# Picking rows by eight classes of node blocks and a masked sum, in a graph layer on one Trainium2 core

## Chip, core and metric

One core of one Trainium2 chip runs the whole program. The metric is the device time of one execution in microseconds, and the runs are compared by their medians. The engines are TensorE (PE; its weight loads are listed as PEld), VectorE (DVE), ScalarE (ACT), GpSimd (POOL) and SyncE (SP); the queues on which SP and ACT issue transfers are listed as SPq and ACTq.

## What is computed

A graph has 6250 nodes with 64 features and 200000 edges, sorted by target node. The reference, cut to its core:

```python
features = x[src]                                       # 200000 rows, any order
Y = relu(concat([features, edge_attr], 1) @ M_W.T + M_b)  # one message of 64 per edge
Z = segment_sum(Y, dst)                                 # 6250 x 64
H = relu(concat([x, Z], 1) @ U_W.T + U_b)
out = layernorm(x + H)                                  # over the 64 features
```

## The kernel before

The node part of the message is worked out once for every node: `Y[node] = x[node] @ M_W[:, :64].T + M_b`, 49 blocks of 128 nodes, kept in SBUF as `Y` and stored to DRAM as `Y_rows`. The edges run in 195 chunks of 1024 and a tail; a chunk is 8 tiles of 128 edges. For each edge the row `Y[src]` has to come to the partition of that edge. From chunk 5 (`X`) on, four ways do this side by side:

- POOL gathers most tiles from `Y_rows`, one indirect transfer for a tile (`gather`, L433). It may run 6 chunks ahead (`G`).
- SP fetches tile 6 of every ninth chunk row by row, 16 rows with each chunk's edge loads (`load_rows`, L395 to L399, in 20 chunks from 19 to 190). The same queue, in program order, loads the edge features of every chunk (`load_edges`, L359 and L360), 4 chunks ahead at most: the load of chunk c waits until PE has turned the edges of chunk c - 4 (`transpose_edges`, L1011).
- ACT does the same for 15 chunks (`load_slow`, L595).
- PE picks 267 tiles, one or two in each chunk (`picked_tiles`). `Y` lies in SBUF as three bf16 thirds whose sum is the fp32 value (`Y_parts`). For one tile DVE builds 49 one-hot matrices of 128 x 128 (`compare_src`, L818: source minus partition against the first node of each block), PE multiplies each by its block's three thirds, 49 matmuls of 192 columns into one PSUM bank (`pick`, L1046), and DVE adds the three thirds into `gathered` (`sum_pick`, L780). The sources reach all partitions by a broadcast transfer (`spread_src`, L495); ACT subtracts the partition's number (`match_src`, L568) and DVE copies the result to PSUM (`copy_match`, L808).

PE's order in chunk c: `add_edges(c)`, the windows of c - 1 (the segment sum, L1053), `transpose_edges(c+1)`, the picks of c + 1. DVE's order: `sum_pick` of c, `compare` (one-hot of the targets, L771), `add_rows(c)` (adds `gathered` to the edge part in PSUM, L802, waiting for all four sources), then `copy_match` and `compare_src` of c + 2. ACT's: `match_src(c+2)`, `spread_src(c+4)`, `copy_edges_T(c+1)` (L554), `rectify(c)` (L574), and its own row fetches. In chunks 0 and 1 ACT also makes the middle thirds and `block_start` (L528), and DVE the last thirds (L746). All orders are written out by hand with semaphores. After the last chunk the update and the layer norm run.

Of the kernel before, what the change touches and what calls it, by code (L numbers as in the profile page):

```python
# [6 lines left out]
def gnn_residual_layernorm_kernel(  # L7
# [11 lines left out]
    fp32 = mybir.dt.float32  # L19
    bf16 = mybir.dt.bfloat16  # L20
    i32 = mybir.dt.int32
    i16 = mybir.dt.int16
# [45 lines left out]
    def picked_tiles(c):  # L68
        if not X <= c < NC:
            return []  # L70
        return [TILES - 2, TILES - 1] if c % 3 == 0 or c % 18 == 17 or c % 54 == 5 else [TILES - 1]


# [4 lines left out]
    row_chunks = [c for c in range(2 * ROWS_EVERY + 1, NC, ROWS_EVERY) if ROWS_TILE not in picked_tiles(c)]  # L78
    row_steps = {row_chunks[t] - s: (t, P - s * ROWS_AT_ONCE - ROWS_AT_ONCE)
                 for t in range(len(row_chunks)) for s in range(-(-P // ROWS_AT_ONCE))}  # L80
    assert ROWS_EVERY * ROWS_AT_ONCE >= P and len(row_chunks) == len(range(2 * ROWS_EVERY + 1, NC, ROWS_EVERY))
# [9 lines left out]
    assert not any(c in row_chunks or ROWS_TILE in picked_tiles(c) for c in slow_chunks)  # L91
# [34 lines left out]
    src_chunks = src[0:NC * CHUNK].rearrange("(c a n) -> c a n", a=1, n=CHUNK)  # L126
# [5 lines left out]
    with ctx:  # L132
# [6 lines left out]
        Y_rows = nc.dram_tensor("Y_rows", [N, D], fp32, kind="Internal").ap()  # L139
        Y_blocks = Y_rows[0:NFULL * W, :].rearrange("(b p) d -> p b d", p=W)  # L140

        def sem(name):
# [18 lines left out]
        onehot_src = [sb(f"onehot_src{u}", [P, NW, P], bf16) for u in range(SLOTS)]  # L161
        src_spread = [sb(f"src_spread{u}", [P, 2 * P], i32) for u in range(SLOTS)]
        match = [sb(f"match{u}", [P, 2 * P], i16) for u in range(2)]
# [6 lines left out]
        sq = onehot_src[0][:, :, :].rearrange("p b e -> p (b e)").bitcast(fp32).rearrange("p (b d) -> p b d", d=D)  # L170
        Y_parts = sb("Y_parts", [P, NW, 3 * D], bf16)
        block_start = sb("block_start", [P, NW, P], i16)
        node_i = sb("node_i", [P, 1], i32)
        minus_node = sb("minus_node", [P, 1])
# [4 lines left out]
        block_start_i = sb("block_start_i", [P, NW], i32)  # L179
# [17 lines left out]
        src_rows = [onehot_src[1][:, 8 * h:8 * h + 16, :].rearrange("p b e -> p (b e)").bitcast(i32)  # L197
                    for h in (0, 2)]
        dst_rows = [XZ[:, h * CHUNK:(h + 1) * CHUNK].bitcast(i32) for h in range(2)]
        src_float = [onehot_src[0][:, 16 * h:16 * h + 16, :].rearrange("p b e -> p (b e)").bitcast(fp32)  # L200
# [274 lines left out]
        def _(act):  # L475
# [12 lines left out]

            def spread_src(c):

                q, j = c - X, picked_tiles(c)[0]
                if q >= SLOTS:

                    act.wait_ge(s_match, q - SLOTS + 1)
# [661 lines left out]
```

## Time and profile before

| What | Value |
|---|---|
| three runs | 1632.71, 1638.05, 1638.44 us; median 1638.05 us |
| span of the profiled execution | 1628.8 us, 9.25 us below that median |
| PE, DVE, ACT, POOL busy | 96%, 89%, 21%, 74% of the span |
| granted TensorE clock, mean | 0.995 of full speed |

The profiled execution is one of its own: what lies around its span is not on the page, and all sums below start from its span. Issue of transfers by SP and ACT is not in the busy times, so SP has none at all: its queue is read from the timeline.

### The profile page before, as it was taken

Reading aid. Unit: us, or ns where it says so; the run is one execution under the profiler, and the core shown is the slowest. Engines: PE = TensorE matmul, PEld = TensorE weight load, DVE = VectorE, ACT = ScalarE, POOL = GpSimd, SP = SyncE. Lnnn points to the kernel's source line nnn. Section 1 sums busy time; section 2 is a strip of 40 time slices with the busy share of each in tenths; the row PEclk is TensorE's granted clock in tenths of the full one; section 3 lists DMA queues with packets and bytes.
Section 4 is the critical chain, followed back from the end, with each engine's and each line's share of the span. In section 5 each row is a group of like instructions: output and inputs, shape, how many; then the busy total and the mean of one; then the engine's idle time right before and its main releaser. Section 6 shows DMA issues by size and latency. Waiting matters only on the chain.

```text
span 1628.8 us, 58067 instructions
## 1 busy us (share of the span) xinstructions
PE 1559.3 (96%) x18908; PEld 1505.1 (92%) x18908; DVE 1447.0 (89%) x1615; ACT 345.9 (21%) x667; POOL 1204.6 (74%) x1283
## 2 busy tenths in 40 slices
PE   5799999999999999999999999999999999999997
PEld 5699999999999999999999999998998999999996
DVE  6889899999988998899989889898989889899995
ACT  4431112121211122221111211121121211121211
POOL 6777777777777777777777777777777777777762
PEclk9999999999999999999999999999999999999999
DMA  8333333333333333333333333333333333333332
GB/s 185 71 66 71 72 76 71 73 73 71 75 74 72 73 68 78 73 76 73 71 73 75 73 75 72 75 72 71 71 75 67 80 66 80 71 76 71 74 66 42
DMA packets 178743, 121.64 MB, mean 75 GB/s; under 512 B 108362, under 2 KB 157246, under 8 KB 178436
## 3 DMA queue, kind: packets, MB, share of 16 engines
q0 software_dynamic: 40352, 41.38, 14.8%
q1 hardware_dynamic: 105766, 56.86, 13.5%
q10 hardware_dynamic: 32318, 19.63, 5.2%
q8 instruction: 152, 2.49, 0.6%
q14 instruction: 155, 1.27, 0.3%
HBM read 114.54 MB, written 3.20 MB: 72 GB/s over the span
## 4 chain that ended last, share of the span: by engine, by line
PE 55%; SPq 20%; issue 14%; DVE 7%; ACTq 2%; ACT 1%; DVEq 0%; DMA 0%; POOL 0%
PE p_pick L1046 39%; SPq L399 13%; PE p_messages L1029 6%; PE p_messages L1053 4%; DVE onehot_src L818 4%; PE p_edges_T L1011 4%; SPq L395 3%; SPq L360 2%; ACTq L595 1%; SPq L359 1%; DVE gathered L780 0%; DVE p_dve L808 0%; DMA row_tile<-Y_rows 0%; PE p_bc L1060 0%; ACT block_start L528 0%
## 5 line engine op out<-in xcount | busy, mean ns | idle before, releaser
L433 POOL DMA_INDIRECT gathered<-Y_rows,src_all x1218 | 1149.3, 944 | 371.6 <-issue 368.6
L1046 PE MATMUL p_pick<-Y_parts,onehot_src 128*128 128x192 bf16 x13083 | 1113.6, 246 | 22.1 <-DVE gathered L780 17.6
L1046 PEld LDWEIGHTS p_pick<-Y_parts,onehot_src 128*128 128x128 bf16 x13083 | 1086.3, 98 | 28.9 <-DVE gathered L780 20.6
L818 DVE TENSOR_TENSOR onehot_src<-p_dve,block_start 128x6272 bf16<-128x6272 int16 x267 | 907.0, 3421 | 6.6
L568 ACT ACTIVATE match<-src_spread,minus_node 128x128 int16<-128x128 int32 (+1 forms) x190 | 84.4, 444 | 870.1 <-issue 870.0
L1029 PE MATMUL p_messages<-w_edges,edges_T 128*128 128x128 f32 x1564 | 212.4, 279 | 6.7 <-ACT edges_T L554 6.7
L1029 PEld LDWEIGHTS p_messages<-w_edges,edges_T 128*128 128x128 f32 x1564 | 190.0, 192 | 8.8 <-issue 6.1
L771 DVE SCALAR_TENSOR_TENSOR onehot<-p_dve,base,dst_all 128x576 f32<-128x576 f32 x195 | 157.4, 807 | 0.1
L554 ACT COPY edges_T<-p_edges_T 128x512 f32<-128x512 f32 x196 | 114.5, 584 | 186.7 <-PE p_edges_T L1011 180.1
L574 ACT ACTIVATE messages<-p_messages 128x512 f32<-128x512 f32 x196 | 117.2, 598 | 170.1 <-DVE p_messages L802 145.4
L1053 PE MATMUL p_messages<-onehot,messages 128*64 128x72 f32 x3126 | 141.6, 233 | 2.6 <-ACT messages L574 2.6
L1011 PE MATMUL p_edges_T<-ident,edges 128*128 128x128 f32 x782 | 128.7, 287 | 13.4 <-DMA edges<-in_edge_attr_dram 10.8
L802 DVE TENSOR_TENSOR p_messages<-p_messages,gathered 128x512 f32<-128x512 f32 x191 | 133.3, 698 | 6.6 <-DMA gathered<-Y_rows,src_all 0.4
L1053 PEld LDWEIGHTS p_messages<-onehot,messages 128*64 128x64 f32 x3126 | 112.5, 137 | 26.4 <-ACT messages L574 2.8
L780 DVE TENSOR_REDUCE gathered<-p_pick 128x64 f32<-128x192 f32 x267 | 90.6, 349 | 44.0 <-PE p_pick L1046 41.8
L1011 PEld LDWEIGHTS p_edges_T<-ident,edges 128*128 128x128 f32 x782 | 82.2, 141 | 29.4 <-DMA edges<-in_edge_attr_dram 12.2
L823 DVE TENSOR_TENSOR XZ<-XZ,p_messages 64x72 f32 x196 | 44.2, 225 | 60.0 <-PE p_messages L1053 51.5
L808 DVE TENSOR_SCALAR p_dve<-match 128x64 int32<-128x64 int32 (+1 forms) x190 | 48.4, 255 | 30.2 <-ACT match L568 23.4
L826 DVE TENSOR_TENSOR XZ<-XZ,p_messages 64x72 f32 x196 | 45.7, 233 | 6.1
L433 POOL DMA_INDIRECT gathered<-in_x_dram,src_first x40 | 39.8, 995 | 15.2 <-issue 11.9
L463 POOL TENSOR_TENSOR Y<-Y,mean 128x512 f32<-128x512 f32 (+1 forms) x7 | 6.5, 935 | 30.2 <-DVE mean L895 30.2
L943 PE MATMUL p_pick<-ident,onehot_src 128*128 128x128 f32 (+1 forms) x32 | 7.0, 386 | 6.5 <-DVE dst_all L685 3.6
(130 smaller groups left out, 206.7 us busy)
## 6 DMA issues: line engine op xcount, KB each, us to landing
row_tile<-Y_rows SPq DMA_DIRECT2D x2560, 0.2 KB
edges<-in_edge_attr_dram SPq DMA_DIRECT2D x190, 192.0 KB
slow_tile<-Y_rows ACTq DMA_DIRECT2D x1920, 0.2 KB
gathered<-Y_rows,src_all POOLq DMA_INDIRECT x1218
edges<-in_edge_attr_dram SPq DMA_DIRECT2D x191, 64.0 KB
src_spread<-in_src_dram ACTq DMA_DIRECT2D x77, 128.0 KB
src_spread<-in_src_dram ACTq DMA_DIRECT2D x113, 64.0 KB
Y_rows<-Y SPq DMA_DIRECT2D x6, 256.0 KB
```

What stands on the lines that cost most here:

```text
L399: sp.dma_start(row_tile[t % 2][r:r + 1, :], Y_rows[bass.ds(end, 1), :]).then_inc(s_rows_landed[t % 2], 16)
L433: nc.gpsimd.indirect_dma_start(out=gathered[c % G][0:parts, j * D:(j + 1) * D], out_offset=None, in_=table, in_offset=bass.IndirectOffsetO ...
L554: nc.scalar.copy(edges_T[c % SLOTS][:, 0:pairs * P], p_edges_T[:, 0:pairs * P]).then_inc(s_edges_T_copied, 1)
L574: nc.scalar.activation(messages[c % SLOTS][:, 0:pairs * P], p_messages[c % SLOTS][:, 0:pairs * P], ACT.Relu).then_inc(s_messages, 1)
L771: nc.vector.scalar_tensor_tensor(out=onehot[c % SLOTS][:, 0:tiles, :], in0=count_b[:, 0:tiles, :], scalar=start, in1=nodes.unsqueeze(2).to ...
L780: nc.vector.tensor_reduce(gathered[c % G][:, j * D:(j + 1) * D], p_pick[k % 2][:, 0:3 * D].rearrange("p (t d) -> p d t", d=D), AX.X, ALU.a ...
L802: nc.vector.tensor_tensor(sums, sums, gathered[c % G][:, 0:cols], ALU.add).then_inc(s_rows_added, 1)
L818: nc.vector.tensor_tensor(onehot_src[k % SLOTS][:, :, :], sources.unsqueeze(1).to_broadcast([P, NW, P]), block_start[:, :, :], ALU.is_equa ...
L1011: last = nc.tensor.transpose(p_edges_T[:, q * P:(q + 1) * P], edges[u][:, q * P:(q + 1) * P], ident[:, :])
L1029: last = nc.tensor.matmul(p_messages[u][:, q * P:(q + 1) * P], edges_T[u][:, q * P:(q + 1) * P], w_edges[:, :], start=(q == 0), stop=(c >= ...
L1046: last = nc.tensor.matmul(p_pick[k % 2][:, 0:3 * D], onehot_src[k % SLOTS][:, b, :], Y_parts[:, b, :], start=(b == 0), stop=(b == NW - 1))
L1053: last = nc.tensor.matmul(p_windows[u][j % 2], messages[u][:, j * D:(j + 1) * D], onehot[u][:, j, :], start=(j < 2), stop=(j >= tiles - 2))
```

## The change

The block of a source is split into a class (its low three bits) and a layer (the rest, 0 to 6). Nodes whose blocks are 8 apart share a class, so one one-hot matrix of a class fits seven blocks, and the pick delivers seven candidate rows for each edge, of which DVE keeps one by a mask and a sum. The thirds move from columns to the outermost dimension of `Y_parts`, and PE adds them in PSUM. The same 267 tiles are picked; POOL's, SP's and ACT's shares of the rows are the same.

```diff
-                for b in range(NW):
-                    last = nc.tensor.matmul(p_pick[k % 2][:, 0:3 * D], onehot_src[k % SLOTS][:, b, :],
-                                            Y_parts[:, b, :], start=(b == 0), stop=(b == NW - 1))
+                for r in range(CLASSES):
+                    blocks = -(-(NW - r) // CLASSES)
+                    for part in range(3):
+                        last = nc.tensor.matmul(p_pick[k % 2][:, 0:blocks * D], onehot_src[k % SRC_SLOTS][:, r, :],
+                                                Y_parts[:, part, r:NW:CLASSES, :], start=(r == 0 and part == 0),
+                                                stop=(r == CLASSES - 1 and part == 2))
```

On DVE the comparison shrinks to 8 x 128 columns of int32 codes against class starts in PSUM; the sum becomes mask and sum; a mask for each chunk is new:

```diff
-                nc.vector.tensor_tensor(onehot_src[k % SLOTS][:, :, :],
-                                        sources.unsqueeze(1).to_broadcast([P, NW, P]),
-                                        block_start[:, :, :], ALU.is_equal).then_inc(s_onehot_src, 1)
+                nc.vector.tensor_tensor(onehot_src[k % SRC_SLOTS][:, :, :],
+                                        sources.unsqueeze(1).to_broadcast([P, CLASSES, P]),
+                                        p_class_node.unsqueeze(2).to_broadcast([P, CLASSES, P]),
+                                        ALU.is_equal).then_inc(s_onehot_src, 1)
-                nc.vector.tensor_reduce(
-                    gathered[c % G][:, j * D:(j + 1) * D],
-                    p_pick[k % 2][:, 0:3 * D].rearrange("p (t d) -> p d t", d=D), AX.X, ALU.add
-                ).then_inc(s_pick_summed, 1)
+                # layers(c), once for each chunk with picks
+                nc.vector.tensor_tensor(layer_mask[c % 2][:, 0:n, :],
+                                        src_layer[:, c, CODED - n:CODED].unsqueeze(2).to_broadcast([P, n, LAYERS]),
+                                        p_layer.unsqueeze(1).to_broadcast([P, n, LAYERS]),
+                                        ALU.is_equal).then_inc(s_layer_mask, 1)
+                # mask_pick(k): frees the PSUM bank
+                nc.vector.tensor_tensor(masked[k % 2][:, :, :],
+                                        p_pick[k % 2][:, 0:LAYERS * D].rearrange("p (b d) -> p b d", d=D),
+                                        layer_mask[c % 2][:, t, :].unsqueeze(2).to_broadcast([P, LAYERS, D]),
+                                        ALU.mult).then_inc(s_masked, 1)
+                # sum_pick(k)
+                nc.vector.tensor_reduce(gathered[c % G][:, j * D:(j + 1) * D],
+                                        masked[k % 2][:, :, :].rearrange("p b d -> p d b"), AX.X, ALU.add
+                                        ).then_inc(s_pick_summed, 1)
```

Around it: `match_src` (ACT) and `copy_match` (DVE) go, as do `block_start` and its two ACT copies. At the start DVE takes the low 10 bits of the sources of tiles 6 and 7 (`src_codes`, two operations of 256 columns) and, after the clearing of `XZ`, their layers (`src_layer`, 390 columns). ACT stores the codes to DRAM (two transfers), and `spread_src` broadcasts from there instead of from `src`, with 4 buffers instead of 3; the first three broadcasts move from the head of ACT's queue to behind the last `copy_high`. DVE's order in a chunk becomes: masks of the picks, `compare`, sums of the picks, window, `add_rows`, `layers(c+1)`, `compare_src` of c + 2. PE's wait before reusing a pick's bank is now for the mask (`s_masked`) and no longer for the sum. The square of the layer norm and the index staging get a buffer of their own (`stage`).

## Rows read from the trace of the kernel before

**Rows 1.** The page: the span, and the busy time of each engine.
```profile
span 1628.8 us, 58067 instructions
PE 1559.3 (96%) x18908; PEld 1505.1 (92%) x18908; DVE 1447.0 (89%) x1615; ACT 345.9 (21%) x667; POOL 1204.6 (74%) x1283
```
**Rows 2.** Waits of POOL: engine, line, what it waited for; total us, times, longest.
```profile
POOL gathered L433 <- DVE p_messages L802: 3.0, 10, 0.3
```
**Rows 3.** Timeline (start us, us, engine, line): first and last full gather, last full add.
```profile
57.34 0.94 POOL L433 DMA_INDIRECT gathered<-Y_rows,src_all  x1 [0.30 <-issue]
...
1577.02 0.94 POOL L433 DMA_INDIRECT gathered<-Y_rows,src_all  x1 [0.30 <-issue]
...
1595.84 0.70 DVE L802 TENSOR_TENSOR p_messages<-p_messages,gathered 128x512 f32<-128x512 f32 x1
```
**Rows 4.** Waits of SP's queue, whole span, then 30 to 110 us.
```profile
SPq L359 <- PE p_edges_T L1011: 52.8, 14, 13.2
...
SPq L359 <- PE p_edges_T L1011: 51.3, 8, 13.2
```
**Rows 5.** Timeline of SP's queue: edges of chunk 12, and of 191 behind the last row batch.
```profile
95.23 0.33 SPq L359 DMA_DIRECT2D edges<-in_edge_attr_dram  x1
...
1561.68 0.36 SPq L359 DMA_DIRECT2D edges<-in_edge_attr_dram  x1
```
**Rows 6.** Waits of PE and of DVE on transfers, whole span.
```profile
PE p_edges_T L1011 <- DMA edges<-in_edge_attr_dram: 10.8, 8, 2.7
...
DVE p_messages L802 <- DMA gathered<-Y_rows,src_all: 0.4, 1, 0.4
```
**Rows 7.** Groups by line: count, busy us, mean ns, idle before.
```profile
L1046 PE MATMUL p_pick<-Y_parts,onehot_src 128*128 128x192 bf16 x13083 | 1113.6, 246 | 22.1 <-DVE gathered L780 17.6
...
L818 DVE TENSOR_TENSOR onehot_src<-p_dve,block_start 128x6272 bf16<-128x6272 int16 x267 | 907.0, 3421 | 6.6
...
L780 DVE TENSOR_REDUCE gathered<-p_pick 128x64 f32<-128x192 f32 x267 | 90.6, 349 | 44.0 <-PE p_pick L1046 41.8
...
L808 DVE TENSOR_SCALAR p_dve<-match 128x64 int32<-128x64 int32 (+1 forms) x190 | 48.4, 255 | 30.2 <-ACT match L568 23.4
```
**Rows 8.** Timeline: two matmuls of 512 columns; groups: one of them, two weight loads.
```profile
1601.89 0.59 PE L1101 MATMUL p_pick<-u_parts,ones_parts 3*128 3x512 bf16 x2
...
L968 PEld LDWEIGHTS p_messages<-ident,xb 128*128 128x128 f32 x24 | 3.9, 184 | 0.4 <-issue 0.4
...
L943 PEld LDWEIGHTS p_pick<-ident,onehot_src 128*128 128x128 f32 x16 | 3.2, 226 | 2.4 <-ACT onehot_src L508 2.4
...
L1101 PE MATMUL p_pick<-u_parts,ones_parts 3*128 3x512 bf16 x4 | 1.2, 374 | 0.0
```
**Rows 9.** Groups by line with their shapes: DVE operations of 512 and 576 columns.
```profile
L771 DVE SCALAR_TENSOR_TENSOR onehot<-p_dve,base,dst_all 128x576 f32<-128x576 f32 x195 | 157.4, 807 | 0.1
L802 DVE TENSOR_TENSOR p_messages<-p_messages,gathered 128x512 f32<-128x512 f32 x190 | 132.9, 699 | 6.6 <-DMA gathered<-Y_rows,src_all 0.4 <-issue 0.3
...
L894 DVE TENSOR_REDUCE total<-Y 128x8 f32<-128x512 f32 x6 | 4.1, 686 | 0.2
```
**Rows 10.** Timeline of the start: first one-hot matrices, first two pairs of picks.
```profile
60.98 6.76 DVE L818 TENSOR_TENSOR onehot_src<-p_dve,block_start 128x6272 bf16<-128x6272 int16 x2
...
64.56 8.25 PE L1046 MATMUL p_pick<-Y_parts,onehot_src 128*128 128x192 bf16 x98 [0.77 <-DVE onehot_src L818]
...
77.16 9.69 PE L1046 MATMUL p_pick<-Y_parts,onehot_src 128*128 128x192 bf16 x98 [2.20 <-DVE gathered L780]
```
**Rows 11.** Timeline: two DVE operations and the gathers that ran beside them.
```profile
13.36 1.18 DVE L690 TENSOR_REDUCE least<-XZ 128x1 f32<-128x1024 int32 x1
...
14.27 0.94 POOL L433 DMA_INDIRECT gathered<-in_x_dram,src_first  x1 [0.31 <-issue]
...
47.60 1.76 DVE L746 TENSOR_TENSOR Y_parts<-onehot_src,Y_parts 128x1536 bf16<-128x1536 f32 x1 [2.02 <-ACT Y_parts L539]
...
48.34 1.83 POOL L433 DMA_INDIRECT gathered<-in_x_dram,src_first  x1 [0.30 <-issue]
```

More of the change, by code:

```diff
@@ L66, in gnn_residual_layernorm_kernel @@
     assert 0 < TP and TT <= TILES and 0 < NB < P
[L68 to L71, printed above, removed]
+    CLASSES = 8
+    CLASS_NODES = CLASSES * W
+    LAYERS = -(-NW // CLASSES)
+    SRC_SLOTS = 4
+    SPREADS = 4
+    CODED = TILES - RT
     ROWS_TILE = TILES - 2
@@ L77, in gnn_residual_layernorm_kernel @@
     ROWS_AT_ONCE = 16
-    row_chunks = [c for c in range(2 * ROWS_EVERY + 1, NC, ROWS_EVERY) if ROWS_TILE not in picked_tiles(c)]
+    row_chunks = list(range(2 * ROWS_EVERY + 1, NC, ROWS_EVERY))
     row_steps = {row_chunks[t] - s: (t, P - s * ROWS_AT_ONCE - ROWS_AT_ONCE)
                  for t in range(len(row_chunks)) for s in range(-(-P // ROWS_AT_ONCE))}
-    assert ROWS_EVERY * ROWS_AT_ONCE >= P and len(row_chunks) == len(range(2 * ROWS_EVERY + 1, NC, ROWS_EVERY))
+    assert ROWS_EVERY * ROWS_AT_ONCE >= P
     SLOW_EVERY = 12
@@ L90, in gnn_residual_layernorm_kernel, with picked_tiles @@
     assert SLOW_STEPS + 1 <= SLOW_EVERY
-    assert not any(c in row_chunks or ROWS_TILE in picked_tiles(c) for c in slow_chunks)
+    assert not any(c in row_chunks for c in slow_chunks)
+    def picked_tiles(c):
+        if not X <= c < NC:
+            return []
+        return [TILES - 2, TILES - 1] if c % 3 == 0 or c % 18 == 17 or c % 54 == 5 else [TILES - 1]
+    assert not any(ROWS_TILE in picked_tiles(c) for c in row_chunks + slow_chunks)
     def gathered_tiles(c):
@@ L139, in gnn_residual_layernorm_kernel @@
         Y_rows = nc.dram_tensor("Y_rows", [N, D], fp32, kind="Internal").ap()
+        codes = nc.dram_tensor("codes", [NC, CODED * P], i32, kind="Internal").ap()
         Y_blocks = Y_rows[0:NFULL * W, :].rearrange("(b p) d -> p b d", p=W)
@@ L235, in gnn_residual_layernorm_kernel @@
         p_count = p_dve[:, 0:WIN]
[L236 removed]
+        p_class_node = p_dve[:, P:P + CLASSES]
+        p_layer = p_dve[:, 0:LAYERS]
         p_windows = [[p_messages[u][h0 * D:(h0 + 1) * D, 0:WIN] for h0 in range(2)] for u in range(SLOTS)]
@@ L549, in _ @@
                 copy_high(g)
+            act.wait_ge(s_codes_stored, 2 * 16)
+            for c in range(X, X + SPREADS - 1):
+                spread_src(c)
             def copy_edges_T(c):
@@ L759, in _ @@
             nc.vector.memset(XZ[D:P, :], 0.0)
+            dve.wait_ge(s_index_even, 2)
+            link(nc.vector.tensor_scalar(src_layer[:, :, :], src_all[:, :, RT:TILES], CLASS_NODES.bit_length() - 1,
+                                         None, ALU.logical_shift_right))
             dve.wait_ge(s_base_copied, 1)
@@ L857, in chunks @@
                     for k in picks_of[c]:
+                        mask_pick(k)
+                    if narrow:
+                        compare(c, base[:, c:c + 1])
+                    for k in picks_of[c]:
                         sum_pick(k)
                     if narrow:
-                        compare(c, base[:, c:c + 1])
                         if c > 0:
```

135 lines of the change are left out of this document (63 added, 72 removed).

## The prediction, made before the changed kernel ran

> **What bounds the kernel now.** I read the page first, then the waits of each engine, then the timelines of the two queues that the page does not count as busy. By the busy times PE is the bound, with DVE close behind [rows 1], and both are what the change relieves. The waits say something else.
>
> POOL hardly ever waited for another engine: 3.0 us in all [rows 2]. From its first gather of `Y_rows` at 57.34 to the last of a full chunk at 1577.02 it ran one gather after the other, 0.94 us and 0.30 us of issue each [rows 3]: 1217 steps in 1519.68 us, 1.249 us each. So POOL is full, whatever PE and DVE do. Its lead over DVE's add is not large: I counted the gathers of each chunk (8 tiles less the picked, SP's and ACT's) and set the end of each chunk's last gather against the start of its add. The lead falls to 3 us near chunk 49, where DVE once waited 0.4 us for a gather to land [rows 6], and is 18.7 us at the last full chunk, whose add starts at 1595.84 [rows 3].
>
> SP's queue waited 52.8 us for PE, but 51.3 of these before 110 us [rows 4]. Once its row batches have begun, behind the edges of chunk 12 at 95.23, it is blocked for 1.5 us in all until the last batch is out at 1561.68 [rows 5]: 1466.5 us of issue for 179 chunks, 8.19 us a chunk. Of a row chunk the last rows must land before its add, and PE has waited for SP's edges 10.8 us [rows 6]. So SP too runs at its own pace from 95 us on, and the end hangs on **when SP's rows begin**. PE and DVE run in step with both queues, with small slack.
>
> **The change, part by part.**
>
> *PE's picks.* Before, the 98 matmuls of a pair of picks take 8.25 us [rows 10], of which one alone is 0.246 [rows 7]: (8.25 - 0.246) / 97 = 82.5 ns for 192 columns, that is 80.0 ns at the 2.4 GHz granted and 2.5 more. Two matmuls of 512 columns take 0.59, one alone 0.374 [rows 8]: 216 ns, or 213.3 and 2.7. So a long matmul streams at the same rate. The new pick has 3 matmuls of 448 and 21 of 384 columns: 9408 columns, just the 49 x 192 of before. It takes 9408 / 2.4 = 3.92 us and 24 x 2.5 ns, 3.98 us, against 49 x 82.5 = 4.04: 0.06 us less, 16 us over 267 picks. The 25 weight loads saved were hidden under the streams.
> What the trace does not show is a moving operand of seven runs of 64 columns, 1 KB apart; all moving operands there are dense. From below, the columns themselves exclude anything under 3.92 us. From above, the nearest row is a weight load: most loads of L943 take every sixth element and last 226 ns, those of L968 are dense and last 184 [rows 8], 23% more; at that the pick would take 4.97 us. I take 3.98: within a run of 64 the elements lie side by side, as in the dense rows.
>
> *DVE.* Away go 3.42 and 0.35 us a pick and 0.255 us a chunk [rows 7], 1046 us in all. In come for each pick: a comparison of 1024 columns, 0.807 + 448 / 0.96 ns = 1.27 us by the 576-column row, which like it reads PSUM; a mask of 448 columns, 0.699 less 64 columns = 0.63; a sum of 448, 0.686 less 64 columns = 0.62 [rows 9]. The layer mask of 7 or 14 columns is between 0 and the 0.255 of the small copy [rows 7]; I take 0.2. That is 2.52 x 267 + 0.2 x 190 = 711 us, so DVE falls by some 335 us to about 1110. The new wait is that of the sum for the mask, on the same engine, and I cost it at nothing beyond the two durations. The second mask of a pair waits for PE's second pick, as the second sum did; behind it are queued `compare`, two sums, a small window add and `add_rows`, 0.63 + 0.81 + 1.24 + 0.70 us and the small one, and then ACT's `rectify`, some 4.3 us in all. PE wants the result after its edge matmuls, windows, turns, at least one pick of 4 us and the next edge matmuls, so about 2 us of cover are left; without it that would show chunk by chunk.
>
> *ACT.* `match` goes, off the path. The broadcast of c + 4 now waits for DVE's comparison of c, made two chunks before, so ACT's copies, its row fetches and `rectify`, queued behind it, do not stand. The store of the codes is issued while ACT waits for PE at the start: nothing.
>
> *The start,* on which SP's first batch hangs. `src_layer` puts about 0.5 us on DVE ahead of chunk 0 (between 0 and the 0.69 of a 512-column operation [rows 9]). The two `block_start` copies leave ACT's queue in chunks 0 and 1, which gives this back and a little more. The first pair of one-hot matrices took DVE 6.76 us from 60.98 on, and the first picks began at 64.56 after a wait of 0.77 us for them; two of the new size take 2.5 us, so this wait goes, and with the 0.6 us that I put down to ACT's freed queue the picks begin 1.4 us earlier. The second pair waited 2.20 us and took 9.69 instead of 8.25 [rows 10], both because DVE was still comparing when it should have freed the banks: 3.6 us. With five picks at 0.06 us the edges of chunk 8 are turned 4.9 to 5.3 us earlier, and as much earlier SP loads chunk 12 and begins its rows. I take 5.0.
>
> *The sum.* SP begins 5.0 us earlier and keeps its pace; of its 1.5 us of waits for PE most go, say 1.4. After its last batch PE has five picks left, 0.3 us, and one small stall. In all 6.8 us: span 1628.8 - 6.8 = 1622.0. The median of the runs is 9.25 above the span, so 1631. In the middle, near chunk 49, POOL holds the adds where they were, since its start does not move, but SP, with four chunks of edges ahead, does not feel that.
>
> *A row and a rule on POOL.* A gather beside DVE's subtraction of two SBUF operands took 1.83 us instead of 0.94, one beside a sum over a single SBUF operand 0.94 [rows 11]. The new comparison and the masks have one operand in PSUM, the new sum is of the second kind: by these rows POOL's 1.249 us stay. The Trainium skill goes further: "SBUF — State Buffer", section "Who interferes with whom", says that a `tensor_scalar` with its operands in SBUF can take the pair of ports that DVE shares with GpSimd, and that the other then stands for the whole instruction. That speaks against the three new operations of this kind at the start (two for the codes, one for the layers): as an estimate by that page POOL begins up to 1 us later, and by the rows it begins at 57.34 as before. The forecast is the same by both, since the end hangs on SP; no row here shows a long `tensor_scalar` beside a gather.
>
> **The rivals.**
>
> *First, PE was the bound after all:* the relief goes through, 16 us of picks and the 17.6 us that PE waited for sums [rows 7]. For it: PE is busy 96%. Against it: the waits of both queues. POOL's own end allows at most 18.7 - 3 = 15.7 us, so 1638 - 16 = 1622.
>
> *Second, nothing reaches the end:* POOL, whose start is fixed, holds the adds near chunk 49, and what SP wins is lost in longer issue. 1637.
>
> *Third, slower:* the strided moving operand costs PE time. PE's slack in the loop is about its waits, 17.6 us for sums and 10.8 for edges [rows 6, 7], 28 us or 0.11 a pick, so from a pick of 4.15 us on PE sets the end. At 4.97 us 0.93 x 267 = 248 us are added, less 28: 1638 + 220 = 1858. For it: no such row. Against it: the run of 64.
>
> *Fourth, slower:* the sum over SBUF holds up POOL. At its full 0.62 us a pick that is 166 us, less POOL's slack of 16: 1788; at a tenth of that nothing shows. The gather beside a sum [rows 11] speaks against it.
>
> *The change does not do what it says:* DVE's new operations are longer. It keeps 1110 - 711 = 399 us of other work and was idle for 182; at half as long again (1067) it would fill 1648, at 1.7 times (1209) the span would be 1790.
>
> **How the numbers follow.** Forecast 68%, first rival 12%, second 10%, third 5%, fourth 3%, last 2%. The predicted time is the forecast's, 1631. Its own width is some 8 us either way: 2 us for the start, the spread of the runs (5.7 us between lowest and highest), and SP's issue, whose batches now and then are longer. The range from 1619 to 1642 takes in the first two rivals and leaves out the slower ones. A measurement of this kernel can tell about 0.5%, 8.2 us, from no change. The forecast lies just inside that: of its 68% I give 28 to faster and 40 to the same. With the first rival faster has 0.40, with the second the same has 0.50, and slower has 0.10.
>
> **What would show it.** L1046 should have 6408 matmuls and 4.0 us for a pick; L818's successor 1.2 to 1.3 us; DVE near 1110 us busy, PE some 15 us less. The edges of chunk 12 should be loaded near 90 us and the last row batch be out near 1555; POOL should still hardly wait and end its last full chunk near 1578, PE should wait more for edges and DVE more for gathers. If picks take over 4.15 us, or a gather is longer than 0.94 beside the new sums, the forecast is wrong; so too if SP's pace from chunk 12 on is not 8.19 us.

## The result, and the profile after

The changed kernel took 1614.34 us (median of four runs, 1612.21 to 1616.04), against 1638.24 us of the kernel before measured with it (four runs, 1632.71 to 1644.37): a ratio of 0.986, with an interval from 0.983 to 0.989. Forecast were 1631 us and a range from 1619 to 1642, so the time lies 4.7 us below the range. The profiled execution took 1616.04 us with a span of 1614.1, which is 14.7 us under the span of before [rows 1]. The medians are 23.9 us apart: the profiled execution of before was a quick one, and what follows accounts for the 14.7 us between the two traces, not for the rest.

From the page of the changed kernel: the span, the busy times, and the shares of the chain that ended last by engine.

```profile
span 1614.1 us, 44797 instructions
PE 1543.2 (96%) x12233; PEld 1060.0 (66%) x12233; DVE 1128.7 (70%) x1885; ACT 263.0 (16%) x475; POOL 1204.4 (75%) x1282
...
POOL 41%; issue 20%; SPq 19%; PE 16%; DVE 3%; DMA 1%; ACT 1%; ACTq 0%; DVEq 0%
```

PE is 16 us less busy and DVE 318 us; POOL has what it had. The chain of before was mostly PE:

```profile
PE 55%; SPq 20%; issue 14%; DVE 7%; ACTq 2%; ACT 1%; DVEq 0%; DMA 0%; POOL 0%
```

Now POOL and SP's queue carry it. The groups of the changed steps, from the page (busy us, mean ns, idle before), answer to [rows 7] and [rows 9]:

```profile
L1062 PE MATMUL p_pick<-Y_parts,onehot_src 128*128 128x384 bf16 (+1 forms) x6408 | 1100.2, 331 | 0.4 <-DVE masked L790 0.4
...
L830 DVE TENSOR_TENSOR onehot_src<-src_spread,p_dve 128x1024 bf16<-128x1024 int32 x267 | 317.5, 1213 | 0.0
L790 DVE TENSOR_TENSOR masked<-p_pick,layer_mask 128x448 f32<-128x448 f32 x267 | 164.4, 620 | 209.4 <-PE p_pick L1062 208.3
...
L799 DVE TENSOR_REDUCE gathered<-masked 128x64 f32<-128x448 f32 x267 | 238.0, 915 | 0.0
...
L779 DVE TENSOR_TENSOR layer_mask<-src_layer,p_dve 128x7 f32<-128x7 int32 (+1 forms) x190 | 31.3, 165 | 5.9
```

Only the sum is far from its forecast: 915 ns instead of 620. Next the waits (engine, line, what for: total us, times, longest), one answer each for POOL, DVE and PE, which answer to [rows 2] and [rows 6]:

```profile
POOL gathered L437 <- DVE p_messages L820: 1.2, 4, 0.3
...
DVE p_messages L820 <- DMA gathered<-Y_rows,src_all: 220.0, 102, 5.2
DVE masked L790 <- PE p_pick L1062: 208.3, 140, 4.5
...
PE p_edges_T L1025 <- DMA edges<-in_edge_attr_dram: 15.0, 15, 3.1
```

DVE now waits 220.0 us for POOL's gathers, where it had waited 0.4: the additions have caught up with POOL. The timelines of POOL, DVE and SP's queue (start us, us), answering to [rows 3] and [rows 5], say when:

```profile
57.79 0.95 POOL L437 DMA_INDIRECT gathered<-Y_rows,src_all  x1 [0.30 <-issue]
...
1577.61 0.94 POOL L437 DMA_INDIRECT gathered<-Y_rows,src_all  x1 [0.30 <-issue]
...
1581.76 0.70 DVE L820 TENSOR_TENSOR p_messages<-p_messages,gathered 128x512 f32<-128x512 f32 x1
...
90.84 0.33 SPq L364 DMA_DIRECT2D edges<-in_edge_attr_dram  x1
...
1548.53 0.36 SPq L364 DMA_DIRECT2D edges<-in_edge_attr_dram  x1
```

POOL's pace is unchanged, (1577.61 - 57.79) / 1217 = 1.249 us a gather. The last full addition starts 14.1 us earlier than before, 3.2 us behind the end of the last gather instead of 17.9. SP loads the edges of chunk 12 4.4 us earlier, and those of chunk 191 13.2 us earlier: the stretch between them, which the prediction left at its pace, shrank from 1466.5 to 1457.7 us.

### The profile page after: what moved, and what is told of

Read it like the earlier page. It is cut to its first block, busy times and chain, and to the rows that moved or that the text cites. A ratio compares the mean times of both kernels' runs of the same rounds, so it can differ in the third digit from the quotient of the medians.

```text
span 1614.1 us, 44797 instructions
## 1 busy us (share of the span) xinstructions
PE 1543.2 (96%) x12233; PEld 1060.0 (66%) x12233; DVE 1128.7 (70%) x1885; ACT 263.0 (16%) x475; POOL 1204.4 (75%) x1282
## 3 DMA queue, kind: packets, MB, share of 16 engines
q14 instruction: 155, 1.27, 0.3%
## 4 chain that ended last, share of the span: by engine, by line
POOL 41%; issue 20%; SPq 19%; PE 16%; DVE 3%; DMA 1%; ACT 1%; ACTq 0%; DVEq 0%
POOL gathered L437 40%; SPq L404 13%; PE p_pick L1062 10%; SPq L400 3%; PE p_messages L1043 2%; SPq L365 1%; PE p_messages L1070 1%; PE p_edges_T L1025 1%; SPq L364 1%; DMA edges<-in_edge_attr_dram 1%; DMA u_stage<-in_L_gnn_U_W_dram 0%; PE p_bc L1077 0%; DVE XZ L757 0%; PE p_messages L982 0%; DVE onehot L772 0%
## 5 line engine op out<-in xcount | busy, mean ns | idle before, releaser
L1062 PE MATMUL p_pick<-Y_parts,onehot_src 128*128 128x384 bf16 (+1 forms) x6408 | 1100.2, 331 | 0.4 <-DVE masked L790 0.4
L1062 PEld LDWEIGHTS p_pick<-Y_parts,onehot_src 128*128 128x128 bf16 x6408 | 628.2, 98 | 419.5 <-issue 6.9
L830 DVE TENSOR_TENSOR onehot_src<-src_spread,p_dve 128x1024 bf16<-128x1024 int32 x267 | 317.5, 1213 | 0.0
L790 DVE TENSOR_TENSOR masked<-p_pick,layer_mask 128x448 f32<-128x448 f32 x267 | 164.4, 620 | 209.4 <-PE p_pick L1062 208.3
L799 DVE TENSOR_REDUCE gathered<-masked 128x64 f32<-128x448 f32 x267 | 238.0, 915 | 0.0
L1043 PEld LDWEIGHTS p_messages<-w_edges,edges_T 128*128 128x128 f32 x1564 | 199.5, 192 | 24.7 <-issue 8.5
L1043 PE MATMUL p_messages<-w_edges,edges_T 128*128 128x128 f32 x1564 | 208.5, 277 | 7.1 <-ACT edges_T L561 6.9
L779 DVE TENSOR_TENSOR layer_mask<-src_layer,p_dve 128x7 f32<-128x7 int32 (+1 forms) x190 | 31.3, 165 | 5.9
L957 PE MATMUL p_pick<-ident,stage 128*128 128x128 f32 (+1 forms) x32 | 7.0, 388 | 5.3 <-DVE dst_all L679 3.6
```

Of the source, the lines that this page charges most:

```text
L790: nc.vector.tensor_tensor(masked[k % 2][:, :, :], p_pick[k % 2][:, 0:LAYERS * D].rearrange("p (b d) -> p b d", d=D), layer_mask[c % 2][:, ...
L799: nc.vector.tensor_reduce(gathered[c % G][:, j * D:(j + 1) * D], masked[k % 2][:, :, :].rearrange("p b d -> p d b"), AX.X, ALU.add).then_i ...
L830: nc.vector.tensor_tensor(onehot_src[k % SRC_SLOTS][:, :, :], sources.unsqueeze(1).to_broadcast([P, CLASSES, P]), p_class_node.unsqueeze(2 ...
L1043: last = nc.tensor.matmul(p_messages[u][:, q * P:(q + 1) * P], edges_T[u][:, q * P:(q + 1) * P], w_edges[:, :], start=(q == 0), stop=(c >= ...
L1062: last = nc.tensor.matmul(p_pick[k % 2][:, 0:blocks * D], onehot_src[k % SRC_SLOTS][:, r, :], Y_parts[:, part, r:NW:CLASSES, :], start=(r ...
```

## The experiments

One table carries most of the readings. Its times are read from the timelines of SP's queue and of DVE in the same way as [rows 3, 5]: the edges of chunk 12, the edges behind SP's last row batch (chunk 191), the stretch between them, the summed durations of the 179 second edge loads in that stretch (the strided one of the two, `edge_ones`), the start of the last full addition, and how long it comes behind those last edges. All in us of the profiled execution.

| kernel | span | edges 12 | edges 191 | stretch | second loads | last add | behind |
|---|---|---|---|---|---|---|---|
| before | 1628.8 | 95.2 | 1561.7 | 1466.5 | 97.7 | 1595.8 | 34.1 |
| before, profiled again | 1629.8 | 93.5 | 1562.8 | 1469.3 | 101.6 | 1596.9 | 34.1 |
| before_48_blocks | 1624.0 | 94.2 | 1557.3 | 1463.1 | 94.9 | 1591.1 | 33.8 |
| before_match_earlier | 1624.6 | 93.7 | 1558.5 | 1464.8 | 96.8 | 1591.7 | 33.2 |
| after | 1614.1 | 90.8 | 1548.5 | 1457.7 | 87.2 | 1581.8 | 33.3 |
| after_pe_more | 1612.2 | 89.9 | 1546.3 | 1456.4 | 89.1 | 1579.8 | 33.5 |
| after_dve_more | 1609.7 | 89.5 | 1542.6 | 1453.1 | 85.0 | 1580.0 | 37.4 |
| after_spread_from_src | 1612.0 | 91.6 | 1544.9 | 1453.3 | 85.0 | 1582.3 | 37.4 |
| after_scalar_more | 1614.0 | 91.2 | 1548.3 | 1457.1 | 88.5 | 1581.6 | 33.3 |
| after_dve_pe_more | 1615.0 | 89.8 | 1548.8 | 1458.9 | 88.0 | 1582.5 | 33.7 |
| after_dve_pe_match_more | 1615.6 | 91.3 | 1549.5 | 1458.3 | 89.5 | 1583.2 | 33.7 |
| after_wide_16bit_more | 1614.6 | 92.3 | 1548.3 | 1456.0 | 86.5 | 1585.3 | 37.0 |
| after_slow_start | 1617.8 | 96.6 | 1551.7 | 1455.1 | 87.0 | 1585.4 | 33.7 |
| after_all_back | 1619.0 | 96.5 | 1552.2 | 1455.7 | 87.6 | 1586.6 | 34.4 |
| after_all_back_sum_bank | 1626.4 | 99.0 | 1554.0 | 1455.0 | 87.1 | 1594.0 | 40.0 |

Without its second loads the stretch is 1367.3 to 1370.9 us in all fifteen rows: SP's pace differs mostly by these loads. The kernel before, profiled again (median 1635.09 us, 1.002, interval 1.000 to 1.005), agrees: its rows began 1.7 us earlier, the stretch was 2.8 us longer, the span 1.0 us longer.

### Is it the work that the change saves?

after_pe_more runs one more matmul of 192 columns with every pick, so that PE has back what the change saves it; after_dve_more makes every comparison twice.

```diff
                 last.then_inc(s_picked, 1)
+                keep_clock(1)
```

> The changed kernel with one matmul of 192 columns more behind each pick, written to an unused bank: PE's pick goes back to 4.06 us, slightly above the 4.04 of before, while DVE keeps its lighter work. If POOL alone sets the time of the changed kernel and PE has slack (its waits there add to some 42 us): within 3 us of it, ratio to the kernel before 0.985 to 0.989. If PE's saving made the gain: 16 to 22 us longer, ratio 0.996 to 1.0.

```diff
+                nc.vector.tensor_tensor(extra[:, :, :], sources.unsqueeze(1).to_broadcast([P, CLASSES, P]),
+                                        p_class_node.unsqueeze(2).to_broadcast([P, CLASSES, P]),
+                                        ALU.is_equal).then_inc(s_extra, 1)
```

> The changed kernel with each comparison of sources made a second time, into a spare buffer: 1.21 us more of DVE for each pick, 324 us in all, so DVE is about as busy as before (some 1450 us), while PE's picks stay at 3.98 us and the start keeps its shorter one-hot matrices. Theory D (what let the adds follow POOL is DVE's relief): DVE falls behind POOL again and the time goes back by 10 us or more, ratio 0.993 to 1.0. Theory S (only SP's earlier start and quicker issue count): within 4 us of the changed kernel, ratio 0.985 to 0.990.

Medians 1614.14 us (0.989, interval 0.986 to 0.992) and 1613.52 us (0.991, 0.988 to 0.995): neither cost is missed when it comes back alone. Then both at once:

> The changed kernel with both costs put back at once: one more matmul of 192 columns per pick (TensorE 4.06 us per pick, as before) and each comparison twice (VectorE 1.2 us more per pick, so about 1450 us busy, as before). Theory: either alone left GpSimd as the bound because SP's rows were also issued sooner; with both back the pick and VectorE hold each other up again, the additions fall behind the Y gathers by 5 us and more near the end, and the span is 1618 to 1626. Rival one: what freed the changed kernel is not these two costs but the picks being ready further ahead (comparison and sum are two separate steps with buffers between them); then GpSimd still sets the end, the additions follow each gather by under 4 us, and the span is 1609 to 1615. Rival two: SP's long issues of edge loads come back with the two costs; then the stretch from the edges of chunk 12 to those after the last row batch is 1463 us or more instead of 1453 to 1458, and the span is 1622 or more.

Measured: 1617.26 us (0.990, 0.986 to 0.994), span 1615.0. The page's busy times, then two waits of DVE:

```profile
PE 1566.2 (97%) x12500; PEld 1075.9 (67%) x12500; DVE 1423.3 (88%) x2152; ACT 265.7 (16%) x475; POOL 1204.1 (75%) x1282
```

```profile
DVE masked L792 <- PE p_pick L1069: 94.8, 55, 3.4
DVE p_messages L822 <- DMA gathered<-Y_rows,src_all: 40.1, 38, 4.2
```

PE and DVE are about as busy as in [rows 1] (PE's weight loads are not: 1075.9 us for 1505.1). The additions follow the gathers by 3.1 to 7.0 us (means over stretches of the chunks); the 7.0 near the end are the lag that was expected, but the span grows by only 0.9 us. So the busy time saved on PE and DVE is not what made the kernel faster, and the expected 1618 to 1626 fell.

### What holds the kernel before?

before_19_rows takes SP's last row batch away (POOL gathers that tile), before_48_blocks leaves one of the 49 blocks out of every pick, and a third kernel does both.

```diff
-    row_chunks = [c for c in range(2 * ROWS_EVERY + 1, NC, ROWS_EVERY) if ROWS_TILE not in picked_tiles(c)]
+    row_chunks = [c for c in range(2 * ROWS_EVERY + 1, NC, ROWS_EVERY) if ROWS_TILE not in picked_tiles(c)][:-1]
...
-                for b in range(NW):
+                for b in range(NW - 1):
```

> The kernel before with SP's last row chunk (190) given to POOL: SP fetches 19 tiles instead of 20 and is done with its rows some 70 us earlier, POOL has one gather more (1.25 us), PE and DVE do the same work. Theory S: the end comes earlier, down to what POOL allows, 18.7 + 1.2 less 3 us of lead: some 10 to 14 us less, ratio 0.991 to 0.994. Theory P: no change within 3 us, ratio 0.998 to 1.002.

> The kernel before with 48 instead of 49 matmuls in each pick; the last block of nodes is left out of the picks. PE's pick falls by 82.5 ns (22 us in all, a little more than the change saved), DVE, SP and POOL do the same work. Theory S: 2 to 4 us less, since SP's queue keeps its pace. Theory P, with PE alone as the bound: 13 to 16 us less, where POOL stops it. Theory P, with DVE as the bound: no change, and PE waits longer for DVE.

> The kernel before with both edits that were run one by one: 19 tiles by SP instead of 20, and 48 matmuls in a pick (the last block of nodes is left out of the picks). Alone they gave 8 us and nothing. If PE is the second bound behind SP, the two together give more than their sum: 12 to 15 us, ratio 0.991 to 0.993, where POOL stops it. If DVE is the second bound: about 8 us as with the rows alone, ratio 0.994 to 0.997.

Medians 1627.05 us (0.995, 0.993 to 0.997), 1636.58 us (1.001, 0.999 to 1.004) and 1619.67 us (0.993, 0.991 to 0.996). A shorter pick by itself gives nothing that can be measured; behind the last edges the addition comes after 33.8 us, as before. Without the last batch SP is done with its rows at 1493.3 us, 68 us sooner. But by then the additions stood 20.5 us behind POOL's gathers (mean of chunks 180 to 194), and PE and DVE won back only some 7 of these, to 13.8 at the last full chunk; with a shorter pick as well it was 10.8 and then 3.3. Against the kernel before measured beside each, the two edits gain 13.6 us together, and 7.2 us and nothing alone. So SP sets the pace to its last batch; behind it comes PE, and PE and DVE, freed of SP, are only a little faster.

### The other parts of the change

The start: in after_slow_start the first four picks' comparisons are made three times.

```diff
+    AGAIN = lambda k: 2 if k < 4 else 0
...
+                for again in range(AGAIN(k)):
+                    nc.vector.tensor_tensor(extra[:, :, :], sources.unsqueeze(1).to_broadcast([P, CLASSES, P]),
```

> The changed kernel with the comparisons of the first four picks made three times (9.7 us more on VectorE, all before SP's first row batch), so that SP begins its rows some 5 us later, as in the kernel before; everything else as changed. Theory, SP has slack now: edges of chunk 12 near 95, the stretch no longer than 1453 to 1458 us, the additions of the first chunks behind but back at GpSimd's pace within 60 chunks, span 1614 to 1618. Rival, the end hangs on when SP begins (the prediction's step): span 1618 to 1621.

Measured: 1619.18 us (0.991, 0.988 to 0.994), span 1617.8. The timelines of SP's queue and of DVE:

```profile
96.61 0.33 SPq L367 DMA_DIRECT2D edges<-in_edge_attr_dram  x1
...
1551.72 0.36 SPq L367 DMA_DIRECT2D edges<-in_edge_attr_dram  x1
...
1585.44 0.70 DVE L824 TENSOR_TENSOR p_messages<-p_messages,gathered 128x512 f32<-128x512 f32 x1
```

SP's rows began 5.8 us later than in the changed kernel; its last batch came out 3.2 us later and the span is 3.7 us longer. By its number the theory that SP has slack holds, at the upper end of its 1614 to 1618; the rival's range began at 1618. But the end did move with SP's start: 3.2 of the 5.8 us came through, and 2.6 went into a stretch that was shorter by as much, so part of the delay was made up.

The match: DVE had waited 23.4 us for ACT's match [rows 7]. before_match_earlier makes it a turn earlier; after_scalar_more gives ACT its time back, and after_dve_pe_match_more its time and the wait, on top of both costs.

```diff
-                if picks_of[c + 2]:
-                    match_src(c + 2)
...
+                if X <= c + 3 < NC:
+                    match_src(c + 3)
                 rectify(c)
```

> The kernel before with one step moved: ScalarE makes the match of a chunk one turn earlier (that of c + 3 ahead of rectify(c), instead of that of c + 2 behind it), so VectorE's copy of it need not wait for ScalarE (23.4 us in 17 waits). Theory, the match's wait is what put the additions behind: those waits go, TensorE's 22 us of waits for VectorE fall by half or more, the lead of the gathers over the additions stays near 8 us to the end, and the span falls by 6 to 10 us, to 1619 to 1623. Rival, the costs and the start count: VectorE waits for TensorE's picks instead, and the span stays 1626 to 1631.

> The changed kernel with an activation of 128 or 256 columns to int16 put back on ScalarE in each of the 190 chunks with picks, where before had its match (444 ns each, 84 us in all), on values that nobody reads. It asks whether SP's shorter stretch (1457.7 us against 1466.5) comes from ScalarE's freed time. Theory: no, ScalarE is under 25% busy either way; the stretch stays 1453 to 1460 us, the span 1610 to 1616. Rival: ScalarE copies the transposed edges later, the edge buffers come free later, SP issues later; the stretch grows to 1463 us or more and the span to 1618 or more.

> The changed kernel with TensorE's and VectorE's costs put back (as in after_dve_pe_more, span 1615.0) and the match's wait too: an activation on ScalarE in the place of the old match, and VectorE's first comparison of a chunk waits for it. Theory, the wait matters: VectorE waits for it 15 to 25 us, TensorE waits for VectorE's masks 10 us or more, span 1619 to 1625. Rival, it does not: span 1613 to 1617.

Medians 1627.6 us (0.997, 0.995 to 0.999), 1616.34 us (0.988, 0.984 to 0.993) and 1618.34 us (0.990, 0.987 to 0.994). On the kernel before the wait for the match went, but PE's wait for sums, expected to fall by half or more, only went from 17.6 us [rows 7] to 15.2:

```profile
PE p_pick L1046 <- DVE gathered L780: 15.2, 12, 2.2
```

The median of before_match_earlier is 5.6 us below that of the kernel before, and its span of 1624.6 us lies between the two expected ranges: on the kernel before, an earlier match is worth a little. On the changed kernel the wait comes back, 21.2 us of it, and the span grows by 0.6 us over that of after_dve_pe_more. There the match is not what the gain hangs on.

All of it together, with costs, match and start put back, and then the bank given back only by the sum, with three one-hot buffers as in the kernel before (the changed kernel has four):

```diff
-                    pe.wait_ge(s_masked, k - 1)
+                    pe.wait_ge(s_pick_summed, k - 1)
```

> The changed kernel with all four put back: one more matmul per pick, each comparison twice, the match's wait, and the first four comparisons three times, so that the first pairs take VectorE as long as before. Theory: these are the parts that made the difference; edges of chunk 12 at 94 to 96, the stretch 1463 to 1468 us, span 1624 to 1630. Rival, something else in the change (the bank given back by the mask, one more one-hot buffer, smaller blocks of work on VectorE) made it: span 1615 to 1621.

> after_all_back with TensorE's bank given back by the sum instead of the mask and three one-hot buffers instead of four. Theory, the slack from these two made the rest: TensorE waits for VectorE 20 us or more (6.0 in after_all_back), the lead of the gathers over the additions grows beyond 10 us, span 1624 to 1632. Rival, they do not count, GpSimd and SP's shorter issues still set the end: span 1617 to 1622, second edge loads 86 to 89 us.

Medians 1620.21 us (0.992, 0.988 to 0.995) and 1628.33 us (0.998, 0.995 to 1.000). First after_all_back, a wait of PE, and the timelines of SP's queue and DVE:

```profile
PE p_pick L1079 <- DVE masked L799: 6.0, 4, 3.5
```

```profile
96.53 0.33 SPq L369 DMA_DIRECT2D edges<-in_edge_attr_dram  x1
...
1552.20 0.36 SPq L369 DMA_DIRECT2D edges<-in_edge_attr_dram  x1
...
1586.58 0.70 DVE L829 TENSOR_TENSOR p_messages<-p_messages,gathered 128x512 f32<-128x512 f32 x1
```

SP's rows begin 1.3 us later than in the kernel before, and the edges of chunk 191 still leave 9.5 us earlier; the last addition follows 34.4 us behind them, as in the kernel before (34.1). The stretch is 10.8 us shorter, and 97.7 - 87.6 = 10.1 of these are in the second edge loads. So of the 14.7 us, 4.9 are the parts put back, the start above all, and 9.8 are SP's shorter issue. The span of 1619.0 lies in the rival's range: something that was not put back makes most of the gain. Then the same rows of after_all_back_sum_bank:

```profile
PE p_pick L1079 <- DVE gathered L808: 16.4, 14, 5.6
```

```profile
1553.97 0.36 SPq L369 DMA_DIRECT2D edges<-in_edge_attr_dram  x1
...
1593.96 0.70 DVE L829 TENSOR_TENSOR p_messages<-p_messages,gathered 128x512 f32<-128x512 f32 x1
```

Here PE waits 10 us more for its banks, and the addition comes 40.0 us behind the last edges: PE and DVE set the end. In this kernel the sum comes behind the masks and `compare`, later than the sum of before did, which led DVE's chunk. So it shows that the release by the mask is needed with this order, not that it was a gain over before; and the second loads stayed at 87.1.

### What shortens the second edge loads?

All twelve profiles of forms of the changed kernel with 179 such loads (eleven in the table, and the one with the contiguous sum below, 87.2) have them at 85.0 to 89.5 us, all four of forms of the kernel before at 94.9 to 101.6. Two more causes were tried: the source of the broadcasts (after_spread_from_src reads `src` again; the one-hot matrices then fit few sources, so most picked rows are left out of its sums), and DVE's wide 16-bit comparison.

```diff
-                              codes[c:c + 1, k0:CODED * P].to_broadcast([P, CODED * P - k0])
+                              src_chunks[c][:, RUN + k0:CHUNK].to_broadcast([P, CODED * P - k0])
```

> The changed kernel with the broadcasts read from the input src, as before, instead of from the stored codes, with the same sizes and the same order; the one-hot matrices are then those of the raw sources, so most picked rows are left out of the sums. It asks whether the table that is read makes SP's issue quicker: from the edges of chunk 12 to those of chunk 191 SP took 1466 us in the kernel before and 1458 in the changed one, and the issue of the second edge load was over 0.6 us 27 times and 13 times. If the table does it: 1464 us or more and 22 times or more. If not: 1456 to 1461 us and 10 to 18 times. The time itself should be within 3 us of the changed kernel by both.

```diff
+                nc.vector.tensor_tensor(wide[:, :, :], p_wide.unsqueeze(1).to_broadcast([P, 17, P]),
+                                        wide_start[:, :, :], ALU.is_equal).then_inc(s_wide, 1)
```

> The changed kernel with one more matmul per pick, and for each pick a comparison of 2176 columns of 16 bits (first operand in PSUM, second and result in SBUF, the form that the kernel before used over 6272 columns) on values that nobody reads: 2176 / 6272 x 3.42 = about 1.2 us, as much VectorE time as in after_dve_pe_more but of the old kind. Theory, that kind lengthens SP's issues: the 179 second edge loads take 91 to 98 us instead of 87, the stretch 1461 us or more, the span 1618 or more. Rival, it does not: 85 to 89 us, span 1613 to 1617.

Medians 1612.85 us (0.989, 0.984 to 0.993) and 1616.44 us (0.990, 0.988 to 0.993); the loads took 85.0 and 86.5 us. Neither lengthens them. One line of each kernel says what kind of difference it is: all 190 second loads (least, median and longest ns), of before and of after.

```profile
L360 SPq DMA_DIRECT2D edges<-in_edge_attr_dram x190: 378/434/1859, 41.3 to 1566.3; - x190
```

```profile
L365 SPq DMA_DIRECT2D edges<-in_edge_attr_dram x190: 406/433/1929, 43.7 to 1551.9; - x190
```

The ordinary issue is the same, 434 and 433 ns, and the longest too. What differs is how often one is long: over 0.6 us were 27 of the 179 before and 12 after (22 to 32 in the four profiles of forms of before, 10 to 17 in the twelve of forms of the changed kernel). The four kernels without SP's last batch have 170 such loads: 98.3 and 87.5 us in the two forms of before, 80.2 and 80.8 in the two of the changed kernel. What goes beyond 434 ns a load is at least 13.7 us in every form of before and at most 11.8 in every form of the changed kernel.

None of these runs varied the amount of program code by much, but the traces show what code does beside the loads. Beside the transfers that the program issues, the page lists transfers of kind `instruction`. Those of queue q8, of before, before_48_blocks, after_all_back and after (packets, MB, share of the 16 DMA engines):

```profile
q8 instruction: 152, 2.49, 0.6%
...
q8 instruction: 150, 2.46, 0.6%
...
q8 instruction: 102, 1.67, 0.4%
...
q8 instruction: 100, 1.64, 0.4%
```

Their number follows PE's program: 37816, 37282, 25000 and 24466 matmuls and weight loads, one transfer for 245 to 249 of them. And the long loads lie beside these transfers. In the trace of before, such a transfer began between 0.75 us ahead of a second load and 0.25 us behind its start 25 times, and 23 of these loads were long; of the other 154, four were. In that of after it was 10 of 10, and two of the other 169. In all 20 traces together 268 of 294 loads with such a transfer are long, and 69 of the other 3250. The longest of before, from the timeline, and what q8 moved meanwhile:

```profile
296.11 1.86 SPq L360 DMA_DIRECT2D edges<-in_edge_attr_dram  x1
...
q8 instruction: 1, 0.02, 4.4%
```

The changed pick has 24 matmuls and weight loads instead of 49 of each, so there are a third fewer of these transfers and fewer loads meet one. Nothing that was put back changes that: all forms of the changed kernel have 100 to 102 of these transfers, all forms of before 150 to 152. This is read from the traces. That the code makes the loads long is not shown by an experiment, as no run makes PE's program as long again as it was and leaves the rest, and the number of meetings also depends on how loads and code fall together (17 in before_19_rows_48_blocks, with 150 transfers). Also not tried were the full width of the old comparison's result and the places of the buffers in memory.

### The strided sum, and a version with more picks

after_sum_contiguous stores the masked rows so that the sum reads its seven candidates one behind the other; the mask then writes with a stride.

```diff
-        masked = [sb(f"masked{u}", [P, LAYERS, D]) for u in range(2)]
+        masked = [sb(f"masked{u}", [P, D, LAYERS]) for u in range(2)]
```

> The changed kernel with the masked rows laid out so that the sum over the seven candidates reads them one behind the other (the mask writes them with a stride instead). It asks whether the 915 ns of the sum, where the prediction took 620, is the stride of what it reads. Theory: yes; the sum falls to 600 to 700 ns, the mask rises from 620 by 0 to 300 ns, and since GpSimd sets the end the span stays 1610 to 1616. Rival: it is the form of the reduction; the sum stays within 50 ns of 915.

Measured: 1616.25 us (0.990, 0.985 to 0.994). The two groups, by line:

```profile
L790 DVE TENSOR_TENSOR masked<-p_pick,layer_mask 128x448 f32<-128x448 f32 x267 | 255.0, 970 | 180.0 <-PE p_pick L1062 178.5 <-issue 0.9
L799 DVE TENSOR_REDUCE gathered<-masked 128x64 f32<-128x448 f32 x267 | 154.9, 603 | 0.0
```

It was the stride: the sum falls from 915 to 603 ns and the mask rises from 620 to 970. The price only moves, 1535 ns for the two together against 1573.

With POOL at its floor, seven more picks (274) and SP's last batch left to POOL take 6 gathers off it:

> The changed kernel with 274 picks: six tiles that POOL gathered (chunks 23, 52, 83, 115, 142, 175) and SP's last row tile (190) are picked by PE too. POOL has 6 gathers less, 7.5 us; PE 7 picks more, 28 us, DVE 7 times 2.75 us. If POOL sets the time of the changed kernel: 6 to 8 us less than it, ratio 0.981 to 0.985. If PE has no slack: 10 us or more longer, ratio 0.992 to 0.996.

> The same layout together with seven more picks and one row batch fewer (274 picks, 6 gathers of Y fewer on GpSimd, SP's last batch left to GpSimd). With the seven picks alone GpSimd ended at 1574.9 us and the span was 1610.7 us: the additions lay 10.6 us behind the gathers near the end. Theory: the bound there is TensorE with the time that VectorE takes to give a bank back, so a shorter sum helps a little: lead 5 to 9 us, span 1605 to 1610. Rival: TensorE alone, which a shorter sum leaves as it is: lead 10 to 11 us, span 1610 to 1612.

Medians 1613.42 us (0.989, 0.986 to 0.993; span 1610.7) and 1613.89 us (0.988, 0.984 to 0.992; span 1609.8). POOL ends 7 us sooner, and 3.4 to 4.3 us of that reach the span; the additions stand 10.6 and 9.6 us behind near the end. Of the expected gain of 6 to 8 us only this part came, and the shorter sum left the lag above the expected 5 to 9 us. No version is measurably faster than the changed kernel.

## Why the prediction was wrong

**What bounds the kernel: right.** The last full addition comes 33 to 34 us behind SP's last row batch in every form in which neither POOL nor PE's banks come later, and a later start of SP's rows moves the end. That PE at 96% busy is not the bound is shown by before_48_blocks, whose shorter pick gained nothing, and by after_dve_pe_more. "PE and DVE run in step with both queues, with small slack" held too: before_19_rows shows how small.

**PE's picks, DVE, ACT: right but for one size.** A pick takes 3.98 us (0.06 less, 16 us in all), so a moving operand in runs of 64 costs nothing, and the third rival falls. The comparison took 1.21 us for 1.27, the mask 0.62 for 0.63, the layers 0.165 for 0.2. The sum took 0.915 for 0.62: its rows had a dense source, and the stride was not bounded as it was for PE. DVE came to 1128.7 us for 1110; nothing hung on it.

**The start: right.** SP began 4.4 us earlier for 5.0. POOL's first gather came 0.45 us later; the Trainium skill ("SBUF — State Buffer", section "Who interferes with whom") had let one expect up to 1 us as an estimate, the rows nothing. The trace lies between, but five other profiles of forms of before have that gather at 57.20 to 58.54 us, so 0.45 us is within their spread and no run shows the effect.

**"Keeps its pace": wrong, and the largest miss.** The sum left SP's stretch at 8.19 us a chunk but for 1.4 us of waits for PE. These did not go (1.5 us as before), and the stretch shrank by 8.8. What the prediction took for the pace of a queue held an irregular part: at the ordinary 434 ns the 179 second loads are 77.7 us, and they took 97.7. After, they took 87.2. The 25 matmuls and as many weight loads that a pick saves entered the prediction as time on PE alone; that their code has to be transferred too, and that the traces show SP's long loads beside such transfers, had no term. The traces alone say so: what makes the loads long stays open as far as an experiment goes. The 20 us were in the trace of before, and the text even names batches that "now and then are longer", but sets only the width of some 8 us for it.

**POOL's own end: two readings off.** The prediction sets the last full addition 18.7 us behind its gathers; by [rows 3] it is 1595.84 - 1577.96 = 17.9. It takes 3 us as the least distance, from chunk 49 of before; in the changed kernel the least is 1.5 us. POOL thus allows 16.4 us, not 15.7, and with a bound from zero to 20 us for SP's long loads the range would have reached down to 1628.8 - 16.4 + 1.9 = 1614.3; the 1.9 us are what lies around a span, below.

**The tail: undersized.** Behind the last batch 1.5 us went, not 0.3 and a small stall (67.1 to 65.6). The three terms make 4.4 + 8.8 + 1.5 = 14.7 us, the measured difference of the spans, where 6.8 were forecast.

**The 9.25 us around the span: wrong.** In every run here the time is 1.8 to 2.0 us above its own span (1616.04 and 1614.1). The 9.25 were no overhead but the distance of one quick execution from the median of others. With 1.9 the forecast of this execution would have been 1623.9, and the 7.9 us missing in the terms above make up the rest.

**The rivals.** The first gave 1622 by POOL's own end, 15.7 us; the kernel ended near POOL's end, but not for the rival's reason: PE's time, put back, changes nothing. That this rival came closest is luck. Fourth and last fall by POOL's unchanged 1.249 us and by DVE's 1128.7. The second, that what SP wins is lost in longer issue, had the sign wrong: issue became shorter.

## To carry to other kernels

Split a queue's stretch into its ordinary issues and the excess of the long ones before calling it a pace, and look at what else the DMA engines carry beside the long ones, code included; the excess can move without any part of the change touching the queue, and belongs in the range whole. Take what lies around the span from runs that give both, never from one profile and another run's median. And when two engines near 90% busy both lose work and the time falls, put the work back before crediting it: here PE and DVE could have kept the time that they saved.

## What was not expected of the hardware

- The strided read costs the sum 312 ns for 448 fp32 elements, and the strided write costs the mask 350. The Trainium skill ("VectorE: DVE Perf Modes", section "The TRN2 errata") gives (N + 151) / 0.96 ns for an fp32 `tensor_tensor`, an estimate of 624 ns for the mask's 448 elements: the mask that writes densely (620) agrees, the one that writes with a stride (970) does not.
- Long issues of SP's strided edge load are about half as many in the changed kernel, 10 us less in all, though the load itself is the same. They lie beside the transfers of kind `instruction` on q8 (268 of the 294 loads beside one are long, 69 of the other 3250), of which there are 100 instead of 152.
- In its last session the kernel before ran between 1619.74 and 1642.34 us in 19 runs; after_all_back_sum_bank, which PE and DVE hold, between 1627.80 and 1629.46 in ten. That the scatter of before is that of SP's long issues fits both, but was not shown.
